# Layer norms of a macaron network: centring and transposing ahead of the power, the scale as a broadcast row, epsilon through the aggregation

### What is the reference?

```
x = x + 0.5 * ffn0(layernorm(x))     # shared expert + 8 experts, all computed, top 2 weighted
x = x + attn0(layernorm(x))          # 4 linear-attention blocks, each with two scaled norms
x = x + 0.5 * ffn0(layernorm(x))
x = x + 0.5 * ffn1(layernorm(x))     # 8 experts, each takes its 64 best tokens
x = x + attn1(layernorm(x))          # causal attention, 16 heads of 8
x = x + 0.5 * ffn1(layernorm(x))

def layernorm(x): m = mean(x); v = var(x); return (x - m) / sqrt(v + 1e-5)
def _ln(x, s, b): ...  return (x - m) * rsqrt(v + 1e-6) * s + b      # inside attn0
```

### Which lines change?

`statistics` loses the epsilon step: the statistics get a third group of three numbers, set once, which holds epsilon times 128 as its share of the squares, so the aggregation gives variance plus epsilon. In the plain norms `xn` is now only centred, and transposed while GpSimd works; ScalarE copies both halves to `xT`; TensorE transposes `rstd`, broadcast along the free side, into a row that repeats on all partitions, and VectorE multiplies the two into z. Where token rows are gathered (`ffn1`) ScalarE makes scaled rows `xs`. The split weights of eight experts have buffers of their own and are made once, for both calls; the buffers of other stages are laid over each other to make room. The memset of `vaug` moves ahead of the first powers and the other four behind the first weights. Spare counts change.

```diff
-SPARE = {"ffn0_norm": 10, "ffn0b_norm": 24, "ffn0_columns": 8, "attn0_norm": 6, "attn0_columns": 4, "attn0_exp": 7,
-         "attn0_inverse": 7, "attn0_norm1": 21, "attn0_norm2": 14, "ffn1_norm": 17, "ffn1_softmax": 14, "ffn1_rank": 11,
-         "ffn1_gather": 4, "ffn1_up": 2, "attn1_norm": 10, "attn1_columns": 6,}
+SPARE = {"ffn0_norm": 7, "ffn0b_norm": 26, "ffn0_columns": 4, "attn0_norm": 9, "attn0_columns": 4, "attn0_exp": 7,
+         "attn0_inverse": 7, "attn0_norm1": 19, "attn0_norm2": 12, "ffn1_norm": 14, "ffn1_softmax": 14, "ffn1_rank": 11,
+         "ffn1_gather": 4, "ffn1_up": 2, "attn1_norm": 10, "attn1_columns": 4}
...
-        stats = sb("stats", [P, HT, 6])
+        stats = {eps: sb(f"stats{k}", [P, HT, 9]) for k, eps in enumerate((EPS_OUT, EPS_IN))}
         mv = sb("mv", [P, HT, 2])
-        ve = sb("ve", [P, HT])
         rstd = sb("rstd", [P, HT])
         xn = sb("xn", [P, HT, P])
+        xs = sb("xs", [P, HT, P])
+        xT = sb("xT", [P, SEQ])
...
-        w_high = sb("w_high", [P, 2, 2 * H0], F32R)
-        w_low = sb("w_low", [P, 2, 2 * H0], F32R)
+        w_high = sb("w_high", [P, EXP, 2 * H0], F32R)
+        w_low = sb("w_low", [P, EXP, 2 * H0], F32R)
...
+        def scale_bank(n):
+            return (4, 5) if n == LN_ATTN0 else (2, 5)
+        def plain(n):
+            return not LN_ATTN0 < n <= ln2(NBLK - 1)
+        PLAIN = [LN_FFN0, LN_ATTN0, LN_FFN0B, LN_FFN1, LN_ATTN1, LN_FFN1B]
...
+            def scales(n):
+                for t in HALVES:
+                    pe.wait_ge(root_ready, HT * n + t + 1)
+                    pe.transpose(ps[:, scale_bank(n)[t], 0:P], rstd[:, t:t + 1].broadcast_to([P, P]), ident[:]).then_inc(scale_ready, 1)
...
-                        pe.wait_ge(wl_done, call * EXP + e)
+                        pe.wait_ge(wl_done, e)
...
                 spare(OUT0[0], ("ffn0_norm", "ffn0b_norm")[call])
                 for t in HALVES:
                     columns(n, t)
+                scales(n)
...
-                        ins = pe.matmul(ps[:, XI, 0:PAIR], xn[:, t, :], onehot[:, t, 2 * c:2 * c + 2, :].rearrange("p e k -> p (e k)"),
+                        ins = pe.matmul(ps[:, XI, 0:PAIR], xs[:, t, :], onehot[:, t, 2 * c:2 * c + 2, :].rearrange("p e k -> p (e k)"),
...
-            def high_weights(call, e):
-                if call == 0:
-                    act.wait_ge(w0_loaded[e], 16)
-                if e >= 3:
-                    act.wait_ge(u_ready, call * EXPERTS0 + e - 1)
-                act.copy(w_high[:, e % 2, :], w0[:, e, 0:2 * H0]).then_inc(wh_done, 1)
+            def turned_columns(n):
+                for t in HALVES:
+                    act.wait_ge(zT_ready, HT * turned_at(n) + t + 1)
+                    act.copy(xT[:, half(t)], ps[:, ln_bank(n)[t], 0:P]).then_inc(xT_done, 1)
+            def high_weights(e):
+                act.wait_ge(w0_loaded[e], 16)
+                act.copy(w_high[:, e - 1, :], w0[:, e, 0:2 * H0]).then_inc(wh_done, 1)
...
-                        high_weights(1, 1)
-                        high_weights(1, 2)
...
+                    act.wait_ge(root_ready, HT * n + t + 1)
+                    act.activation(xs[:, t, :], xn[:, t, :], ACT.Identity, scale=rstd[:, t:t + 1]).then_inc(xs_done, 1)
...
-            def statistics(src, eps, add=None):
+            def statistics(n, src, eps, add=None, centred=True):
                 marks = [0, 0]
                         if add is not None:
                             marks[t] = own.did(add(t))
                     elif k == 1:
-                        marks[t] = own.did(dve.bn_stats(stats[:, t, :], src[:, t, :]))
-                    elif k == 2:
-                        marks[t] = own.did(dve.bn_aggr(mv[:, t, :], stats[:, t, :]))
+                        marks[t] = own.did(dve.bn_stats(stats[eps][:, t, 0:6], src[:, t, :]))
                     else:
-                        dve.tensor_scalar(ve[:, t:t + 1], mv[:, t, 1:2], eps, None, ALU.add).then_inc(var_ready, 1)
-                for k in range(5):
-                    if k < 4:
-                        step(k, 0)
-                    if k > 0:
-                        step(k - 1, 1)
+                        dve.bn_aggr(mv[:, t, :], stats[eps][:, t, :]).then_inc(var_ready, 1)
+                def centre(t):
+                    dve.wait_ge(var_ready, HT * n + t + 1)
+                    dve.tensor_scalar(xn[:, t, :], src[:, t, :], mv[:, t, 0:1], None, ALU.subtract).then_inc(xn_ready, 1)
+                step(0, 0)
+                step(1, 0)
+                step(0, 1)
+                step(2, 0)
+                step(1, 1)
+                if centred:
+                    centre(0)
+                step(2, 1)
+                if centred:
+                    centre(1)
+            def plain_norm(n, add=None):
+                statistics(n, x, EPS_OUT, add)
+                for t in HALVES:
+                    dve.wait_ge(xT_done, HT * PLAIN.index(n) + t + 1)
+                    dve.wait_ge(scale_ready, HT * PLAIN.index(n) + t + 1)
+                    dve.tensor_tensor(z[:, half(t)], xT[:, half(t)], ps[:, scale_bank(n)[t], 0:P], ALU.mult).then_inc(z_ready[t], 1)
             def layer_norm(n, src, eps, add=None):
-                statistics(src, eps, add)
+                statistics(n, src, eps, add, centred=False)
...
-                layer_norm(n, x, EPS_OUT, last)
-                columns(n)
+                plain_norm(n, last)
...
+            for eps in (EPS_OUT, EPS_IN):
+                own.did(pool.memset(stats[eps][:, :, 6:8], 0.0))
+                own.did(pool.memset(stats[eps][:, :, 8:9], eps * P))
...
-                pool.tensor_tensor(rstd[:, t:t + 1], ve[:, t:t + 1], mhalf[:, t:t + 1], ALU.pow).then_inc(root_ready, 1)
+                pool.tensor_tensor(rstd[:, t:t + 1], mv[:, t, 1:2], mhalf[:, t:t + 1], ALU.pow).then_inc(root_ready, 1)
+            own.did(pool.memset(vaug[:], 0.0))
             for i in HALVES:
                 root(i)
-            own.did(pool.memset(tie[:], -TINY))
+            def low_weights(e):
+                pool.wait_ge(wh_done, e)
+                pool.tensor_tensor(w_low[:, e - 1, :], w0[:, e, 0:2 * H0], w_high[:, e - 1, :].bitcast(F32), ALU.subtract).then_inc(wl_done, 1)
+            low_weights(1)
+            low_weights(2)
...
-            own.did(pool.memset(vaug[:], 0.0))
+            low_weights(3)
+            own.did(pool.memset(tie[:], -TINY))
+            low_weights(4)
...
-            ffn0(0, range(1, EXPERTS0))
-            for n in range(LN_ATTN0, ln2(NBLK - 1)):
+            for n in range(LN_ATTN0, LN_FFN1 + 1):
                 roots(n)
-            ffn0(1, range(1, 3))
-            roots(ln2(NBLK - 1))
-            roots(LN_FFN0B)
-            ffn0(1, range(3, EXPERTS0))
-            roots(LN_FFN1)
+            own.wait()
             ffn1(0)
```

More of the change, by code:

```diff
@@ L166, in macaron @@
         cw = sb("cw", [P, HT, EXP])
-        w_high = sb("w_high", [P, 2, 2 * H0], F32R)
-        w_low = sb("w_low", [P, 2, 2 * H0], F32R)
+        w_high = sb("w_high", [P, EXP, 2 * H0], F32R)
+        w_low = sb("w_low", [P, EXP, 2 * H0], F32R)
         z_high = sb("z_high", [P, SEQ], F32R)
         z_low = sb("z_low", [P, SEQ], F32R)
[L171 to L175, removed]
+        wide = sb("wide", [P, 4, HT0 * SEQ])
+        gate, prod = wide[:, 0:2, :], wide[:, 2:4, :]
+        beats = sb("beats", [P, 2, SEQ])
+        ek, rk = beats[:, 0, :], beats[:, 1, :]
         eq = sb("eq", [P, SEQ])
@@ L193, in macaron @@
         prb = sb("prb", [P, HT, EXP])
-        beats = sb("beats", [P, 2, SEQ])
         rank = sb("rank", [P, HT, EXP])
@@ L199, in macaron @@
         xin = sb("xin", [P, PAIRS, PAIR])
-        h1 = sb("h1", [P, EXP, F1T, CAP])
+        h1 = wide[:].rearrange("p n c -> p (n c)").rearrange("p (e f k) -> p e f k", e=EXP, f=F1T)
         y1 = sb("y1", [P, PAIRS, P])
@@ L236, in macaron @@
         var_ready, root_ready, xn_ready = sem("var_ready"), sem("root_ready"), sem("xn_ready")
+        xT_done, scale_ready, xs_done = sem("xT_done"), sem("scale_ready"), sem("xs_done")
         zT_ready, z_ready = sem("zT_ready"), [sem(f"z_ready{t}") for t in HALVES]
@@ L336, in up @@
                             else:
-                                pe.matmul(o, w_high[:, e % 2, w], z_high[:], start=True, stop=False)
-                                pe.matmul(o, w_high[:, e % 2, w], z_low[:], start=False, stop=False)
-                                ins = pe.matmul(o, w_low[:, e % 2, w], z_high[:], start=False, stop=True)
+                                pe.matmul(o, w_high[:, e - 1, w], z_high[:], start=True, stop=False)
+                                pe.matmul(o, w_high[:, e - 1, w], z_low[:], start=False, stop=False)
+                                ins = pe.matmul(o, w_low[:, e - 1, w], z_high[:], start=False, stop=True)
                         ins.then_inc(done, 1)
@@ L398, in attn0 @@
                     columns(LN_ATTN0, t)
+                scales(LN_ATTN0)
```

(48 more changed lines are left out.)

### What does the profiler show before the change?

One profiled execution on the slowest core, in us unless ns is written; L12 is line 12 of the kernel. 1 busy time (PEld: TensorE's weight loads), 2 busy tenths in 40 slices (PEclk: granted clock), 3 DMA queues, 4 the chain that ended last, 5 costly groups with the idle time before them and its releaser, 6 DMA issues.

```text
span 224.1 us, 4235 instructions; the slowest of 8 cores (219.0 to 224.1 us)
## 1 busy us (share of the span) xinstructions
PE 199.1 (89%) x1644; PEld 168.8 (75%) x1644; DVE 111.2 (50%) x417; ACT 92.8 (41%) x190; POOL 45.7 (20%) x80
## 2 busy tenths in 40 slices
PE   4799996988989888796969999899988999899995
PEld 2599994776767658575859999689977567678984
DVE  3364654653652661564446565596026780459400
ACT  2335523715646555473313544204336147431340
POOL 5635511011011010115111551123000000012200
PEclk9999997999999999998879999999999999999999
DMA  4999999000000000000000000000000000000000
GB/s 71 295 314 340 345 341 333 37 0 0 3 0 0 3 1 0 0 3 0 0 0 3 0 1 3 0 0 3 0 3 1 0 4 3 0 0 3 0 3 23
DMA packets 3158, 11.98 MB, mean 53 GB/s; under 512 B 449, under 2 KB 961, under 8 KB 2882
## 3 DMA queue, kind: packets, MB, share of 16 engines
q1 hardware_dynamic: 3138, 11.71, 16.5%
HBM read 11.57 MB, written 0.13 MB: 52 GB/s over the span
## 4 chain that ended last, share of the span: by engine, by line
PE 66%; DVE 17%; ACT 6%; POOL 5%; issue 4%; DMA 1%; DVEq 0%
PE ps L348 7%; PE ps L496 7%; PE ps L308 6%; POOL rstd L1174 5%; PE ps L430 4%; PE ps L508 4%; PE ps L337 4%; PE ps L338 3%; PE ps L339 3%; PE ps L438 3%; PE ps L335 3%; DVE xn L883 3%; PE ps L299 2%; PE ps L525 2%; PE ps L405 2%
## 5 line engine op out<-in xcount | busy, mean ns | idle before, releaser
L308 PE MATMUL ps<-ident_b 128*128 128x256 bf16 x366 | 48.6, 282 | 2.4 <-DVE ident_b L1145 2.4
L308 PEld LDWEIGHTS ps<-ident_b 128*128 128x128 bf16 x366 | 36.9, 103 | 8.8 <-DVE ident_b L1145 2.4
L1174 POOL TENSOR_TENSOR rstd<-ve,mhalf 128x1 f32<-128x1 f32 x28 | 14.9, 548 | 118.8 <-DVE ve L870 118.8
L1199 POOL TENSOR_TENSOR w_low<-w,w_high 128x512 fp32r<-128x512 f32 x16 | 20.5, 1286 | 24.3 <-ACT w_high L702 24.2
L905 DVE TENSOR_TENSOR prod<-gate,ps 128x512 f32<-128x512 f32 x18 | 12.4, 688 | 19.4 <-ACT gate L719 12.4
L337 PE MATMUL ps<-z_high,w_high 128*128 128x256 f32 x64 | 19.4, 304 | 0.0
L299 PE MATMUL ps<-ident,xn 128*128 128x128 f32 x26 | 8.5, 335 | 12.2 <-DVE xn L883 12.0
L348 PE MATMUL ps<-w,prod 128*128 128x128 f32 x144 | 19.1, 276 | 0.0
L339 PE MATMUL ps<-z_high,w_low 128*128 128x256 f32 x64 | 18.1, 282 | 0.0
L338 PE MATMUL ps<-z_low,w_high 128*128 128x256 f32 x64 | 18.0, 282 | 0.0
L348 PEld LDWEIGHTS ps<-w,prod 128*128 128x128 f32 x144 | 17.6, 192 | 0.3
(11 more groups left out here) (174 smaller groups left out, 357.3 us busy)
## 6 DMA issues: line engine op xcount, KB each, us to landing
w<-w_in SPq DMA_DIRECT2D x2, 2048.0 KB, 25.5
w<-w_in SPq DMA_DIRECT2D x9, 384.0 KB, 9.0
wb<-wb_in SPq DMA_DIRECT2D x4, 768.0 KB, 15.1
wa<-wa_in SPq DMA_DIRECT2D x1, 256.0 KB, 16.9
rope<-rope_in SPq DMA_DIRECT2D x1, 256.0 KB, 17.8
x<-x_in SPq DMA_DIRECT2D x1, 128.0 KB, 2.2
x_out<-x SPq DMA_DIRECT2D x1, 128.0 KB, 1.8
cols<-cols_in SPq DMA_DIRECT2D x1, 32.0 KB
```

Source lines behind the costliest of these rows:

```text
L308: pe.matmul(ps[:, bank, 0:SPARE_WIDTH].rearrange("p (n c) -> p n c", c=P), ident_b[:], ident_b[:, None, :].broadcast_to([P, SPARE_WIDTH // ...
L1174: pool.tensor_tensor(rstd[:, t:t + 1], ve[:, t:t + 1], mhalf[:, t:t + 1], ALU.pow).then_inc(root_ready, 1)
L1199: pool.tensor_tensor(w_low[:, e % 2, :], w0[:, e, 0:2 * H0], w_high[:, e % 2, :].bitcast(F32), ALU.subtract).then_inc(wl_done, 1)
```

### What were the times without the change?

| | |
|---|---|
| time, median of 3 (range) | 226.14 us (225.63 to 226.45) |
| profiled execution: time, span | 225.86 us, 224.1 us (core 7) |
| spans of the cores 0 to 7 | 221.8, 219.0, 221.6, 220.8, 219.7, 219.0, 222.4, 224.1 us |
| granted TensorE clock of the cores 0 to 7 | 0.984, 1.0, 0.984, 0.985, 0.992, 1.0, 0.977, 0.977 |
| busy: TensorE, VectorE, ScalarE, GpSimd | 199.1, 111.2, 92.8, 45.7 us |
| chain that ended last | PE 66%, DVE 17%, ACT 6%, POOL 5%, issue 4% |
| GpSimd: power, 28 times | 14.9 us, 548 ns each |
| GpSimd: low part of the weights, 16 times | 20.5 us, 1286 ns each |
| GpSimd at 4.87 to 6.73 us | five memsets |
| GpSimd at 101.31 to 103.80 us | two low parts of the weights |

### What was predicted before the run?

TensorE was taken to set the time in most stretches, but to wait on a chain around every layer norm. Gains of 3.3 + 1.6 + 3.5 + 2.4 + 0.8 = 11.6 us gave 214.5 us, range 211.5 to 218.5.

### Faster or slower?

Change in run time: -4.0%.

| | before | changed |
|---|---|---|
| time, median of 4 (range) | 226.06 us (225.63 to 226.45) | 216.70 us (216.27 to 218.84) |
| ratio (95% interval) | | 0.960 (0.957 to 0.963) |
| profiled execution: time, span (core 7) | 225.86, 224.1 us | 216.27, 214.6 us |
| spans of the eight cores | 219.0 to 224.1 us | 212.3 to 214.6 us |
| granted clock of the cores | 0.977 to 1.0 | 0.983 to 0.992 |

A forecast was written before the change was run, and what follows sets the result against it.

The forecast's parts named there:

- Epsilon: All 14 norms: without the separate epsilon step ahead of the power, each norm's chain gets 0.2 us shorter.
- New order: Six plain norms: centring, transposing and the copy out of PSUM run beside the power, gaining 0.35 us for each norm.
- GpSimd beside the centring: Start and last block: moved memsets and no second weight split stop GpSimd slowing the centring, gaining 1.5 + 0.9 us.
- Spare counts: Ahead of the expert layers: fewer spare products give about 0.8 us more.
- The clock: Norm ahead of attention blocks, last first norm, second expert layer: TensorE's clock holds instead of dropping, counted as 3.5 us.
- some core may still slip: Allowance in the clock gain: the slowest core can gain up to 5 us, but only 3.5 us is counted.

### Why was the prediction right, and which of its terms were off?

The main cause of the 9.4 us is a shorter chain through VectorE, GpSimd and TensorE around the 14 norms, and the largest single piece of it is the epsilon step: with that step alone put back the kernel took 223.2 us instead of 219.1 on the same chip, where the whole change gained 8.9. That is why the forecast of a clear gain was right: 214.5 us with a range to 218.5 were forecast, 216.7 measured. A core with a mean granted clock of 1.0 needed 210.6 us, and one of the kernel before 219.0.

The prices below come from stages, stretches between the same two instructions in each kernel, compared on cores at full clock. Behind the first expert layer they sum to 183.3 us before and 177.4 changed, 5.9 us. Put back, the pieces come to 6.1 us: epsilon 3.6, the order of the norms 1.1 (on top of the old spare counts), the spare counts 0.6, the second split of the weights 0.8; they overlap a little. Term by term:

- *Epsilon: 0.2 us for each norm.* Right in kind, too small. In the old order of the norms it is 0.28 us each (a power that starts 0.55 us behind the aggregation's start, then 0.26), in the new order 0.27 at scaled norms and up to 0.44 at plain ones: 3.6 us in all against 2.8 forecast. It was read as the instruction's 0.14 us and a small gap; the gap is as long as the instruction. In block 0 it is worth nothing, since TensorE ends its spare products later than the norm's chain.
- *New order: 0.35 us for each of six plain norms.* Too large: 2.1 us were forecast. With the old order put back (on top of the old spare counts) the stages grew by 1.07 us in sum, 0.24 to 0.38 at each of four norms, and shrank by 0.15 at the last. The centring left the chain, but the transposes of the scale queue behind those of the rows, and VectorE multiplies both halves one behind the other (0.48 us) where ScalarE and VectorE had copied one each: 0.79 us from the second power to z, instead of 1.09. At the first norm z ready at 5.6 us is no gain in itself, as TensorE then waits 1.54 us for its weights. That this term came out 1.0 us too large and the epsilon term 0.8 us too small cancels by luck.
- *GpSimd beside the centring: 1.5 us at the start, 0.9 in the last block.* The second is exact: with the second split back, that stage grew by 0.92 us and the centring took 1.28 us again. The Trainium skill ("SBUF — State Buffer", section "Who interferes with whom") says that a VectorE instruction in a two-port mode and a GpSimd instruction exclude each other for their whole length, and that one with at most one SBUF input outside that mode doesn't contend. The traces agree: centring from SBUF took 1.28 and 1.84 us instead of 0.35, the multiply with one PSUM operand 0.25 us beside a memset. At the start the forecast put the gain down to the moved memsets, and that is only one of two ways to it. With the memsets back in place in the new order nothing was lost, as the centring comes ahead of them; with the memsets moved and the norm in the old order the second centring took 0.35 us and z was ready at 5.94 us, 0.9 us ahead of the first product (core 0). Either alone is enough, and the two don't add up. What was gained, 1.6 us in the median core, ends at the arrival of the weights (first product at 7.62 us, first cast of split weights at 9.10, on core 7). The 2.4 us of core 7, the slowest, hold 1.66 us of something else: eight products that took 3.62 us before and 1.96 after.
- *Spare counts: 0.8 us.* Measured 0.64 us with the old counts back, because transposes stood behind spare products: at the last norm the centred half was ready at 183.34 us and its transpose started at 184.20. But 0.21 us of it lie in the first attention block and not ahead of an expert layer.
- *The clock: 3.5 us.* By the granted clock this term was mis-sized: it gave 1.3 us on core 7. It held where it was said to, at the norm ahead of the attention blocks, in the last block and at the second expert layer: no core of the profiled execution was at half clock there, and behind the first expert layer core 7 of the kernel before had lost 187.74 - 183.31 = 4.4 us to it. But the changed kernel pays 179.08 - 177.42 = 1.7 us for a half-clock stretch in the first attention block (two of eight cores, at 42 to 47 us), and 22.12 - 20.66 = 1.5 us for a stretch at 0.81 in the first expert layer, on all cores. The forecast had left "some core may still slip" and had nothing for 0.81. The 2.2 us that are missing here are as large as the gap between forecast and measurement. Where they are booked is in part a choice: with the eight faster products of the start, which the granted clock doesn't show, the clock gave about 2.9 us on core 7, and it is the chain at the start that gave only 0.8 us there.

One piece is open: the stage with the up products of block 2 was 0.35 us longer in the kernel before than epsilon explains. There VectorE waited 0.64 us instead of 0.28 for ScalarE's reciprocal, on every core looked at. No run isolated it.

### What carries over to other kernels?

A tiny instruction in a chain can cost more than its length; here 0.14 us was 0.28. A constant that the instruction ahead can take in (epsilon as a third group of the statistics) was worth more here, 3.6 us, than work moved beside a long operation, 1.1 us, where what stays behind it queues on two engines. When two changes each remove the same stall, as the moved memsets and the new order did at the start, their gains must not be added. When a chain gets shorter, the filler work timed to the old chain becomes the wait and has to be counted anew. Read stages on cores at full clock first, then price the clock apart.

### What did the runs show of the hardware that was not expected?

TensorE has a third granted level here, 0.81, beside the half clock of 1.2 GHz and the full 2.4. On the chip of the main measurement the profiled execution of the kernel before never showed it, and that of the changed kernel showed it on all eight cores, from about 20 us to 29 us (cores 4 to 7) or 35 us (cores 0 to 3). On another chip, in the run of the changed kernel with the old spare counts, it began at about 15 us on four cores and lasted to about 175 us, and was absent on the other four. Mean clocks of the cores of that run:

```profile
core 0: 228.4 us, clock 0.868
core 1: 229.9 us, clock 0.864
core 2: 211.0 us, clock 0.998
core 3: 213.6 us, clock 0.990
core 4: 229.4 us, clock 0.864
core 5: 231.4 us, clock 0.860
core 6: 211.5 us, clock 0.999
core 7: 211.8 us, clock 0.999
```

The Trainium skill ("TensorE: Matmul & The Clock Gate", section "Seeing it yourself") names a peak-current limiter that takes a whole die of four cores to 13/16. The level agrees (0.81); its reach doesn't, as these lines show pairs of cores held (0 and 1, 4 and 5) beside neighbours on the same die at full clock. The measurement decides. What sets it off was not tested. That the earlier and denser start of the changed kernel does is only a guess, and two things speak against it: on that other chip the kernel before had cores at a mean clock near 0.86 in all seven executions, and the changed kernel with only the old place of GpSimd's memsets, whose start and stages are the same, had no core at 0.81 in its profiled execution, though it had in others. So it is open whether the 1.5 us that the level cost in the first expert layer come with the change.

On the cost side, 17 us of span between two cores in the same execution of the same program (228.4 us on core 0, 211.0 on core 2) come from this level, more than the whole change.

A granted clock of 1.00 in the profile doesn't say that TensorE ran at full rate in the first microseconds. Busy time by window of two cores of the run with the old place of the memsets, core 5 and then core 4:

```profile
12.00:18.00 6.00, 6.00 (x28) 5.95 (x29) 3.39 (x20) 1.31 (x3) 1.75 (x2) 1.00 1.00 321
12.00:18.00 6.00, 6.00 (x54) 6.00 (x53) 4.51 (x19) 3.41 (x7) 3.28 (x3) 1.00 1.00 301
```

Both read 1.00 and a full busy share, but core 5 got through 28 products where core 4 got through 54. The first expert layer took 23.43 us on core 5 against 20.65. Its span was 217.4 us at a mean clock of 0.991, against 210.7 at 1.000, and only 1.7 us of that lie in the half-clock stretch that the profile does show. The duration of a known product tells what the mean clock leaves out.
